# First attention of a four-block kernel: one head per 32-partition strip, two row tiles at a time

**Trace summary.** The page is one execution under the profiler, slowest core; times in us unless marked ns, Lnnn a source line. Parts: engine busy times, 40 slices in busy tenths (PEclk is TensorE's granted clock), DMA queues, the critical chain, the costliest instruction groups (busy, mean ns, idle before and its releaser), DMA issues.

```text
span 407.1 us, 6856 instructions; the slowest of 8 cores (401.6 to 407.1 us)
## 1 busy us (share of the span) xinstructions
PE 348.7 (86%) x2662; PEld 238.1 (58%) x2662; DVE 267.9 (66%) x430; ACT 204.3 (50%) x425; POOL 83.7 (21%) x126
## 2 busy tenths in 40 slices
PE   5618899999999999999999997373796879999692
PEld 2404466655665566556655544252564879999581
DVE  0818777777777777777777402555755578898856
ACT  3300276787787777867777773231261222333231
POOL 2840000002221122220000002332001504434203
PEclk9755589999999999999999999866599579999987
DMA  6359500001100020000000005019200000000000
GB/s 172 60 63 258 175 2 2 2 2 28 14 2 3 1 32 10 2 2 2 2 2 1 2 3 104 0 45 215 56 5 2 0 2 0 2 1 2 1 2 14
DMA packets 8833, 13.16 MB, mean 32 GB/s; under 512 B 2048, under 2 KB 7168, under 8 KB 8288
## 3 DMA queue, kind: packets, MB, share of 16 engines
q1 hardware_dynamic: 8176, 11.27, 12.1%
q0 software_dynamic: 624, 1.44, 2.0%
HBM read 7.27 MB, written 0.13 MB: 18 GB/s over the span
## 4 chain that ended last, share of the span: by engine, by line
PE 74%; DVE 9%; DMA 7%; SPq 3%; POOL 2%; ACT 2%; issue 2%; POOLq 0%; DVEq 0%
PE ps_hi L595 18%; PE ps_hi L607 16%; PE ps_lo L578 16%; DMA q<-q_lo 3%; PE ps_hi L855 3%; PE ps_hi L856 3%; PE ps_hi L857 3%; DMA k_rep<-qk_p 2%; POOL k L405 2%; PE ps_lo L855 2%; PE ps_lo L856 1%; PE ps_lo L857 1%; DMA xb<-k_rows 1%; SPq L363 1%; DVE mx L1155 1%
## 5 line engine op out<-in xcount | busy, mean ns | idle before, releaser
L1155 DVE TENSOR_REDUCE mx<-ps_lo 128x1 f32<-128x1024 f32 x128 | 151.0, 1220 | 57.0 <-PE ps_lo L578 57.0
L986 ACT ACTIVATE probs<-ps_hi 128x512 f32<-128x512 f32 x256 | 139.2, 601 | 46.1 <-PE ps_hi L595 45.1
L595 PE MATMUL ps_hi<-q,k 128*128 128x512 f32 x256 | 98.8, 431 | 1.7 <-DMA q<-mrow 1.7
L578 PE MATMUL ps_lo<-k,q 96*128 96x512 f32 x256 | 88.5, 432 | 9.5 <-DMA q<-q_lo 8.4
L607 PE MATMUL ps_hi<-probs,v_all 128*32 128x256 f32 x1024 | 69.8, 386 | 0.0
L578 PEld LDWEIGHTS ps_lo<-k,q 96*128 96x128 f32 x256 | 51.3, 206 | 26.7 <-DMA k<-k_lo 8.5
L595 PEld LDWEIGHTS ps_hi<-q,k 128*128 128x128 f32 x256 | 43.8, 192 | 31.5 <-ACT probs L986 16.3
L607 PEld LDWEIGHTS ps_hi<-probs,v_all 128*32 128x32 f32 x1024 | 26.1, 109 | 35.7 <-ACT probs L986 23.6
L441 POOL TENSOR_SCALAR mx_parts<-mx 128x8 fp32r<-128x8 f32 x16 | 3.8, 235 | 176.4 <-DVE mx L1155 176.4
L1343 DVE SCALAR_TENSOR_TENSOR tok<-ps_hi,w_rt,tok 128x256 f32<-128x256 f32 (+1 forms) x64 | 29.0, 510 | 6.2 <-PE ps_hi L857 5.1
L855 PE MATMUL ps_hi<-w_hi,op_hi 128*128 128x256 f32 (+1 forms) x84 | 25.6, 305 | 0.0
(11 more groups left out here) (261 smaller groups left out, 410.2 us busy)
## 6 DMA issues: line engine op xcount, KB each, us to landing
w_raw<-w_exp SPq DMA_DIRECT2D x4, 1024.0 KB, 10.5
q_rep<-qk_p SPq DMA_DIRECT2D x12, 128.0 KB, 5.4
q<-q_hi SPq DMA_DIRECT2D x8, 128.0 KB
k_rep<-qk_p POOLq DMA_DIRECT2D x8, 128.0 KB, 4.7
xa<-x SPq DMA_DIRECT2D x2, 256.0 KB, 3.3
xb<-k_rows SPq DMA_DIRECT2D x1, 512.0 KB, 5.9
q<-q_lo SPq DMA_DIRECT2D x4, 128.0 KB
q_rep<-seg_rows SPq DMA_DIRECT2D x2, 256.0 KB, 4.6
```

What stands on the lines that cost most here:

```text
L578: mm = pe.matmul(bank(2 * (m % 2) + a), q0[0:MAX0, c0:c0 + P], k0[0:MAX0, g * S + a * QN:g * S + (a + 1) * QN], start=True, stop=True)
L595: pe.matmul(bank(4 + (2 * n + a) % 3), k0[:, g * S + kb * P:g * S + (kb + 1) * P], q0[:, c0:c0 + QN], start=True, stop=True).then_inc(s0_p ...
L986: act.activation(probs[:, n % P_RING, a * QN:(a + 1) * QN], bank(4 + (2 * n + a) % 3), ACT.Exp).then_inc(s0_free, 1)
L1155: dve.reduce_max(mx0[:, j % 2, i:i + 1], bank(2 * (m % 2), 2), AX_X).then_inc(max0_done, 1)
```

**Timings so far.**

| what | us |
|---|---|
| time, median of 3 runs | 408.37 |
| span of the profiled execution, slowest core | 407.1 |
| TensorE busy | 348.7 |
| VectorE busy | 267.9 |
| ScalarE busy | 204.3 |
| GpSimd busy | 83.7 |

**Task.**

```python
def _L0_attn_ref(x, Wq, Wk, Wv, Wo):      # 16 heads of 8 channels, 4 key/value heads
    q = (x @ Wq).reshape(b, s, H, HD).transpose(0, 2, 1, 3)
    k = jnp.repeat((x @ Wk).reshape(b, s, KV, HD).transpose(0, 2, 1, 3), GROUPS, axis=1)
    v = jnp.repeat((x @ Wv).reshape(b, s, KV, HD).transpose(0, 2, 1, 3), GROUPS, axis=1)
    attn = jnp.einsum('bhqd,bhkd->bhqk', q, k) * HD ** (-0.5)
    attn = attn + slopes[None, :, None, None] * rel[None, None, :, :]   # rel = key - query position
    out = jnp.einsum('bhqk,bhkd->bhqd', jax.nn.softmax(attn, axis=-1), v)
    return out.transpose(0, 2, 1, 3).reshape(b, s, H * HD) @ Wo

x = _layernorm(x + _L0_attn_ref(x, ...))                # the stage that the change is in
x = _layernorm(x + _L0_ffn_ref(x, w_re, w_im, bias))    # a fixed linear map, two DFTs folded in
x = _layernorm(x + _L1_attn_ref(x, W_qkv, W_out))       # attention in segments of 128, every second key
x = _layernorm(x + _L1_ffn_ref(x, ...))                 # 16 experts project q, k, v; attention; 16 output experts
```

**Modification.** Each head gets a strip of 32 partitions: 24 rows of query or key parts (8 rows each of first part, second part, first part against first, first, second), two rows of positions and slopes, two rows of maxima. Four strips hold the four heads of a group, for queries and keys alike. The rows are put there by products with matrices of zeros and ones on TensorE and copied out of PSUM by ScalarE (one by VectorE), in place of the DMAs and broadcasts. A job is now two heads by 512 queries; there are still 16 jobs of 8 steps. A maxima step multiplies a tile of 128 queries of two heads with 512 keys, in two row tiles of 26 rows; a scores step multiplies 128 keys of two heads with 512 queries, in two row tiles of 28 rows. The number of products and their 512 columns are as before, and so are ScalarE's and VectorE's tiles of 512 and 1024 columns. A second small VectorE operation per job joins the maxima of the two halves of the keys. The input comes transposed from the host, so the transposes at the start are gone. The copies of the expert weights go from ScalarE to GpSimd. The preparation of the second block moves in between the steps, and half of the queries are finished after half of the jobs, so that their output projection goes into the last steps of the loop.

```diff
-PAIRS = 3
-BIAS0 = 32
-MAX0 = 96
-Q_RING = 2
-GN = HG * S
+STRIP = 32
+BIAS0 = 24
+MAX0 = 26
+K0_ROWS = 28
+W_FIRST = 2 * P
+W_PLACE = W_FIRST + G * DH
+W_MORE = W_PLACE + 3 * P
...
 AHEAD = 12
 NU = H * KB
+JOBS = H
 OW = S // 4
...
-        q0 = sb("q0", [P, Q_RING * GN], F32R, first)
+        q0 = sb("q0", [P, G * S], F32R, first)
         k0 = sb("k0", [P, G * S], F32R, first)
...
+        def job(j):
+            return j // KB, j % KB // 2, j % 2
+
+        def strip(b, s):
+            return (2 * b + s) * STRIP
...
-        def heads_banks(f, part):
-            return bank(2 if part and not f else 0, 2)
+        def heads_banks(f, a):
+            return bank((0 if a else 4) + 2 * f, 2)
+
+        def max0_banks(m):
+            return bank(4 + 2 * (m % 2), 2)
+
+        def score0_bank(n, s):
+            return bank((2 * n + s) % 3)
...
         def o_bank():
-            return bank(7)
+            return bank(3)
...
+            sp.dma_start(w0[:, 0:W_FIRST], w_in0[:, 0:W_FIRST]).then_inc(ld_w0, 16)
             for f in range(NQ):
-                sp.dma_start(xa[:, f * QUAD:(f + 1) * QUAD, :], x[:, f * QUAD:(f + 1) * QUAD, :]).then_inc(ld_x[f], 16)
-                if f == 0:
-                    sp.dma_start(ident_sb[:], ident).then_inc(ld_c, 16)
-                    sp.dma_start(w0[:], w_in0).then_inc(ld_c, 16)
-            sp.dma_start(slope_sb[:], slopes).then_inc(ld_rows0, 16)
-            sp.dma_start(group_sb[:], group_scale).then_inc(ld_rows0, 16)
-            sp.dma_start(k_stage, k_rows).then_inc(ld_rows0, 16)
+                sp.dma_start(x0T[:, f * QN:(f + 1) * QN], x_t[:, f * QN:(f + 1) * QN]).then_inc(ld_x[f], 16)
...
             sp.wait_ge(max0_ps, 1)
             for n in range(4):
                 at = slice(n * 4 * WC, (n + 1) * 4 * WC)
                 sp.dma_start(w_raw[:, at], w_exp[:, at]).then_inc(ld_we[n], 16)
...
             def store_max(j):
+                a, g, b = job(j)
                 sp.wait_ge(mrow0_set, j + 1)
-                c0 = slot(j // HG) + j % HG * S
-                sp.dma_start(q0[MAX0:MAX0 + 2, c0:c0 + S].bitcast(F32).rearrange("o (r n) -> o r n", n=P),
-                             mrow0[:, j % 2, :].bitcast(F32)).then_inc(mrow0_in[j % 2], 16)
-
-            for j in range(H):
+                if a == 0 and b == 0:
+                    sp.wait_ge(placed_act, placed(g, 3))
+                for part in range(2):
+                    row = strip(b, 0) + MAX0 + part
+                    dst = q0[row:row + STRIP + 1:STRIP, g * S + a * QN:g * S + (a + 1) * QN].bitcast(F32)
+                    sp.dma_start(dst.rearrange("h (i n) -> h i n", n=P),
+                                 mrow0[part * KB:(part + 1) * KB, j % 2, :].bitcast(F32)).then_inc(mrow0_in[j % 2], 16)
+
+            for j in range(JOBS):
                 store_max(j)
-                g = j // HG + 1
-                if j % HG == 0 and Q_RING <= g < G:
-                    sp.wait_ge(s0_ps, 2 * HG * KB * (g - Q_RING + 1))
-                    for i in range(PAIRS):
-                        load_q0(g, i)
 
...
+            pool.wait_ge(ld_small, 7 * 16)
+            pool.tensor_tensor(sim_sq[:], sim_sb[:], sim_sb[:], ALU.mult).then_inc(sim_sq_set, 1)
...
-            def second_part(n):
+            def parts_of(n):
                 at = slice(n * WC, (n + 1) * WC)
+                pool.wait_ge(ld_we[n // 4], 16)
+                pool.tensor_copy(w_hi[:, at], w_raw[:, at]).then_inc(w_hi_set, 1)
                 pool.wait_ge(w_hi_set, n + 1)
                 pool.tensor_tensor(w_lo[:, at], w_raw[:, at], w_hi[:, at].bitcast(F32),
                                    ALU.subtract).then_inc(w_lo_set, 1)
...
-            for j in range(H):
-
...
+            for j in range(JOBS):
+
+                pool.wait_ge(mx_whole_set, j + 1)
...
-                for n in (2 * (j - 4), 2 * (j - 4) + 1):
+                pool.wait_ge(mx_parts_set, j + 1)
+                for n in (2 * (j - 2), 2 * (j - 2) + 1):
                     if 0 <= n < NWC:
-                        second_part(n)
...
+            def q_product(f):
+                pe.matmul(bank((4, 6)[f]), w0[:, 0:P], x0T[:, f * QN:(f + 1) * QN], start=True, stop=True).then_inc(
+                    proj_ps, 1)
+
+            def k_product(f):
+                if f == 0:
+                    pe.wait_ge(rows_set, 1)
+                pe.matmul(bank((5, 7)[f]), w0[:, P:2 * P], x0T[:, f * QN:(f + 1) * QN], start=True, stop=False)
+                pe.matmul(bank((5, 7)[f]), rows_r[:, S:S + P], rows_r[:, f * QN:(f + 1) * QN], start=False,
+                          stop=True).then_inc(proj_ps, 1)
+
+            def place_rows(g, item):
+                if g == 1 and item == 1:
+                    pe.wait_ge(placed_dve, 1)
+                elif g:
+                    pe.wait_ge(placed_act, placed(g - 1, item))
+                else:
+                    pe.wait_ge(lo_set, (1, 2, 3, 4)[item])
+                dst, at, rows = bank(item), half_of(item), slice(g * STRIP, (g + 1) * STRIP)
+                if item in (0, 3):
+                    pe.matmul(dst, place[rows, 0:P], q_hi[rows, at], start=True, stop=False)
+                    mm = pe.matmul(dst, place[rows, P:2 * P], q_lo[rows, at], start=False, stop=True)
+                else:
+                    mm = pe.matmul(dst, place[rows, 2 * P:3 * P], kk[rows, at], start=True, stop=True)
+                mm.then_inc(placed_ps, 1)
+
+            def values0():
+                pe.wait_ge(placed_act, placed(G - 1, 3))
+                for t in range(NT):
+                    mm = pe.matmul(o_bank()[:, t * 32:(t + 1) * 32], x0T[:, t * P:(t + 1) * P],
+                                   w0[:, W_FIRST:W_FIRST + G * DH], start=True, stop=True)
+                mm.then_inc(v0_ps, 1)
+
+            def dft_first():
...
 
             def maxima(m):
-                j, i = m // KB, m % KB
-                g = j // HG
+                j, c, i = m // KB, m % KB // QUAD, m % QUAD
+                a, g, b = job(j)
                 if m == 0:
-                    pe.wait_ge(ld_k, 3 * 16)
-                    pe.wait_ge(sim_root, 1)
-                    pe.wait_ge(dft_c_sb, 1)
-                    pe.wait_ge(lo_set, 2 * NQ)
-                    pe.wait_ge(v0_sb, 1)
-                if m % (HG * KB) == 0:
-                    pe.wait_ge(ld_q[g % Q_RING], 3 * 16 * (g // Q_RING + 1))
-                    pe.wait_ge(rows_set, 2 + G)
+                    pe.wait_ge(placed_act, placed(0, 0))
+                    pe.wait_ge(placed_dve, 1)
+                    pe.wait_ge(lo_set, 2)
+                elif m == 1:
+                    pe.wait_ge(lo_set, 4)
+                elif m == QUAD:
+                    pe.wait_ge(placed_act, placed(0, 2))
+                if a == 0 and b == 0 and g and m % KB == 0:
+                    pe.wait_ge(placed_act, placed(g, 3))
                 if m >= 2:
                     pe.wait_ge(max0_done, m - 1)
-                c0 = slot(g) + j % HG * S + i * P
-                for a in range(2):
-                    mm = pe.matmul(bank(2 * (m % 2) + a), q0[0:MAX0, c0:c0 + P],
-                                   k0[0:MAX0, g * S + a * QN:g * S + (a + 1) * QN], start=True, stop=True)
+                q_at = g * S + a * QN + i * P
+                k_at = g * S + c * QN
+                for s in range(2):
+                    rows = slice(strip(b, s), strip(b, s) + MAX0)
+                    mm = pe.matmul(max0_banks(m)[:, s * QN:(s + 1) * QN], q0[rows, q_at:q_at + P],
+                                   k0[rows, k_at:k_at + QN], start=True, stop=True, tile_position=(strip(b, s), 0))
                 mm.then_inc(max0_ps, 1)
 
             def max_T(j):
+                if j == 0:
+                    pe.wait_ge(v0_sb, 1)
...
-            def scores(n, a):
+            def scores(n, s):
                 j, kb = n // KB, n % KB
-                g = j // HG
-                if kb == 0 and a == 0:
-                    pe.wait_ge(mrow0_in[j % 2], 16 * (j // 2 + 1))
-                if 2 * n + a >= 3:
-                    pe.wait_ge(s0_free, 2 * n + a - 2)
-                c0 = slot(g) + j % HG * S + a * QN
-                pe.matmul(bank(4 + (2 * n + a) % 3), k0[:, g * S + kb * P:g * S + (kb + 1) * P], q0[:, c0:c0 + QN],
-                          start=True, stop=True).then_inc(s0_ps, 1)
+                a, g, b = job(j)
+                if kb == 0 and s == 0:
+                    pe.wait_ge(mrow0_in[j % 2], 32 * (j // 2 + 1))
+                if n == 0 and s == 0:
+                    pe.wait_ge(sim_root, 1)
+                    pe.wait_ge(dft_c_sb, 1)
+                if 2 * n + s >= 3:
+                    pe.wait_ge(s0_free, 2 * n + s - 2)
+                rows = slice(strip(b, s), strip(b, s) + K0_ROWS)
+                q_at, k_at = g * S + a * QN, g * S + kb * P
+                pe.matmul(score0_bank(n, s), k0[rows, k_at:k_at + P], q0[rows, q_at:q_at + QN], start=True, stop=True,
```

(190 more changed lines are left out.)

269 lines of the change are left out of this document (86 added, 183 removed).

**Outcome.** Run time went up by 14.1%.

The kernel after the change takes 466.18 us (median of 4 runs, 465.4 to 474.7) against 408.24 us before: 1.141 times as long (95% interval 1.139 to 1.144). Its profiled execution spans 464.7 us on the slowest core, core 0, against 407.1 us.

A forecast was written before the change was run, and what follows sets the result against it. TensorE was taken to set the first attention's pace, with three nearly equal engines after the change at 1.33 us a step. Loop, start and tail gave 408 - 27 - 12 - 2 = 367 us, range 356 to 383.

The forecast's parts named there:

- TensorE needs at most 1.20 us a step: First attention's loop: one scores and one maxima product hidden, leaving 0.38 + 0.32 + 0.5 us a step, from 1.54.
- 27 us less: First attention's loop: 0.21 us saved per step over 128 steps.
- The two products of a kind run beside each other: First attention's loop: two maxima or two scores products, now in different row tiles, overlap, hiding one of each.
- 1.33 us a step, since three engines are about equally long: First attention's loop: TensorE 1.20, VectorE 1.18 and ScalarE 1.09 us, in fixed order, won't run at their bare maximum.
- With gaps on TensorE its clock falls to half, about 455 us: Loop rival, strongest way to a slower kernel: products alone take 2 us a step; slower in all given 0.04.
- The start gains 12 us: Before the loop: placing products replace a DMA, maxima begin near 16 us, scores near 35 in place of 46.9.
- The tail gives 2 us: End of the first attention stage: half of the projection is done early, 2 us less.

**Why the prediction was wrong.**

**The main cause.** The change makes the kernel 58 us slower because its products are 26 and 28 rows high in place of 96 and 128, and with those TensorE stays at half speed, 1.2 GHz, through most of the loop on most cores. The eight output products of two steps, which have the same shape in both kernels, take 1.86 us in place of 1.00. The kernel before with nothing but the heights cut to 28 rows takes 567.94 us in place of 408.4, at a granted clock of 0.50 in its loop on all eight cores; the kernel after with 128-row products in every place takes 408.94 us, at full clock. The values in the operands change along with the height in these two runs. They don't in a third comparison: one extra product per step whose result is not read makes the kernel after take 456.69 us where it is 128 rows high, and 535.76 us where it is 28 rows high. The Trainium skill, in "TensorE: Matmul & The Clock Gate", Part 1, ties the clock to how busy TensorE has been; with low products in the kernel before it was busy 80.00 of 80 us and got 0.50. So busy time as the profile counts it doesn't tell, and the measurement decides.

**"TensorE needs at most 1.20 us a step": wrong, and the step that failed.** The durations of a product (at most 0.38 us for a scores product, 0.32 for a maxima product, 0.5 for a step's outputs) were taken from the loop at full clock and carried over to products of another height, as if the clock did not depend on them. At half clock a step takes 4.12 / 2 = 2.06 us. At full clock the term was near: core 2 had TensorE busy for 37.45 us over 29.5 steps, 1.27 us a step with the small products. Over 128 steps the loop lasted 261.1 us in place of 198.7, where 27 us less had been forecast.

**"The two products of a kind run beside each other": right.** At full clock two scores products end within 0.47 to 0.50 us of the start of the first, against 0.66 us in the kernel with 128-row products, and at half clock 0.72 to 0.79 us against 1.15 us in the kernel with low products one after the other. The Trainium skill, in "TensorE: Matmul & The Clock Gate", Part 3, says that matmuls in different row groups run concurrently, and the traces agree.

**"1.33 us a step, since three engines are about equally long": right where the clock was full.** Core 2 of the kernel after had the full clock from about 51 to 109 us; in the 40 us from 60 it did 59 exponentials, 29.5 steps, so 1.36 us each. At that rate all the way the loop would be (2.06 - 1.36) x 128 = 90 us shorter and the kernel near 376 us; that is an estimate from these figures, and no run here had it on all cores. Of the kernel after itself the quickest core in four executions took 407.8 us. One core came nearer: with one more low product in each maxima step, core 7 reached full speed at about 107 us and ended at 401.5 us, while the other seven took 478.1 to 484.4 us.

**"With gaps on TensorE its clock falls to half, about 455 us": the size was near, the cause for the most part another.** This was named as the strongest way to a slower kernel, and a slower kernel was given 0.04. The 2 us a step that it took from the half clock are the 2.06 measured, and so its time is near the 466 measured. A gap may well start the fall: on the two cores that had come to full clock TensorE sat idle for 0.83 and 0.51 us until a DMA of maxima landed, and 1.2 us later its products were at half speed. That was seen in the trace and not tested. But gaps are not what keeps it there, and on the six other cores the products were at half speed from the start of the loop up to 280 us. With the 28-row extra product TensorE was busy 97% of the time, at half speed on all cores; with the same product 128 rows high it had full speed on all cores for most of the loop, though each one cost 0.42 us.

**"The start gains 12 us": mis-sized, 2.9 us.** On the slowest core the first exponential starts at 44.8 us in place of 47.7; core by core the gain is 1.7 to 8.2 us. Maxima begin there at about 20 us in place of 30, where 16 had been counted on. GpSimd takes the square roots for the routing of the last block (2.92 us) and copies before the first split of maxima, in its program's order, and TensorE waits 4.3 us for that split. The first placing products run at half speed too: 0.43 us each, where those of core 1, still at full clock, take 0.23. The queue of GpSimd had not been looked at. **"The tail gives 2 us":** all that follows the last exponential is 1.9 us shorter between the slowest cores, and between 0.2 us longer and 3.7 us shorter core by core, so no run shows this term by itself.

**What to carry to other kernels.**

A small contraction put in row tiles pays only if TensorE keeps its full clock, and products of 26 and 28 rows did not keep it here on most cores, at a busy share of 96 to 100%. Before such a change, cut the height alone in the old kernel and run it: that one edit would have shown 568 us against 408. When products slow down, look first at an operation that the change left alone, on every core, before any wait is explained.

**What the runs showed that was not expected.**

- The granted clock in the record can be wrong for a whole loop. In the kernel after core 0 shows 1.00 and core 1 shows 0.50, with the same 1.86 us for the eight output products of two steps (16 records). The Trainium skill says in "TensorE: Matmul & The Clock Gate", Part 1, that such records can be unreliable, and the trace agrees; here the durations of a product of known shape told the clock.
- The same program gives some cores the full clock for part of the loop and others none up to 280 us (spans 429.0 to 464.7 us in one execution). Core 2 came up at about 51 us, with TensorE busy 12.00 of the 12 us from 40 us on; core 1 was busy 12.00 us there too and stayed at 0.50. Why those cores stays open.
- A full float32 product of 128 columns and 128 rows takes 0.42 us at full clock in two records, twice the 0.2 us that had been counted on when it was put in as a filler.
- A high product among low ones costs more than its own time, since the low ones don't run beside it: one of 512 columns per step took the kernel after from 466 to 579 us, 0.88 us a step, while it stayed at half clock on most cores.
